# Expert attention: VectorE folds the third pair's exponentials into GpSimd's sum ahead of the products by ones

### Which function is being tuned?

```python
def _expert(x, Wqkv, bqkv, Wo, bo, g1, be1, W1, bf1, W2, bf2, g2, be2):
    ...
    attn = jax.nn.softmax(jnp.einsum('bhqd,bhkd->bhqk', q * scale, k), axis=-1)
    ctx = jnp.einsum('bhqk,bhkd->bhqd', attn, v).transpose(0, 2, 1, 3).reshape(b, s, d)
    ctx = ctx @ Wo.T + bo
    x = _layernorm(x + ctx, g1, be1)
    h = jax.nn.gelu(x @ W1.T + bf1, approximate=False)
    h = jax.nn.gelu(h @ W2.T + bf2, approximate=False)
    return _layernorm(x + h, g2, be2)
```

### What was edited?

VectorE gets `fold`: for each of the four heads it adds the exponentials of pair 2 (`prob[0]`) into `acc`. It comes ahead of the last maximum of the chunk in a group 0 (in a chunk alone in its segment, behind it), and behind `mix` of group 0 for a group 1. TensorE multiplies the new `acc` by ones where it multiplied pair 2 before, behind the group's last scores, and the products by ones between the scores of pair 3 are gone. ScalarE waits for the fold before it writes the next group's pair 0 into the same buffer.

```diff
@@ -1085,7 +1085,7 @@
         st_done, st_read, pv_done = s.sem("st_done"), s.sem("st_read"), s.sem("pv_done")
         rden_ready, ctx_ready, o_done, o_read = (s.sem(n) for n in ("rden_ready", "ctx_ready", "o_done", "o_read"))
         bn1_step, mv1_ready, xb_ready, ln1_step, x1_ready = (s.sem(n) for n in ("bn1_step", "mv1_ready", "xb_ready", "ln1_step", "x1_ready"))
-        acc_ready, acc_used = s.sem("acc_ready"), s.sem("acc_used")
+        acc_ready, acc_used, folded = s.sem("acc_ready"), s.sem("acc_used"), s.sem("folded")
         x1t_done, x1t_ready, h_done, h_ready = (s.sem(n) for n in ("x1t_done", "x1t_ready", "h_done", "h_ready"))
         z_done, z_read, hg_ready, y2_ready = (s.sem(n) for n in ("z_done", "z_read", "hg_ready", "y2_ready"))
         bn2_step, mv2_ready, ln2_step, y_ready, ys_out = (s.sem(n) for n in ("bn2_step", "mv2_ready", "ln2_step", "y_ready", "ys_out"))
@@ -1337,6 +1337,13 @@
                 v.scalar_tensor_tensor(out=mpad[:, h % HG, :, KR + 1], in0=mx[:, h % 2], scalar=-1.0,
                                        in1=mpad[:, h % HG, :, KR].bitcast(F32), op0=ALU.mult, op1=ALU.subtract).then_inc(mneg_ready, 1)
 
+            def fold(j, s, g, w):
+                unit = (s + j) * G + g
+                for x in range(HG):
+                    v.wait_ge(acc_ready, unit * HG + x + 1)
+                    v.wait_ge(st_read, unit * ST + MT + HG * (CP - 2) + x + 1)
+                    v.tensor_tensor(acc[:, x, :, 0:w * P], acc[:, x, :, 0:w * P], prob[:, 0, x, :, 0:w * P], ALU.add).then_inc(folded, 1)
+
             def mix(j, s, g, w):
                 v.wait_ge(pv_done, (s + j) * G + g + 1)
                 v.reciprocal(rden[:, g, 0:w * P], ps[:, 6 + g, QB:QB + w * P]).then_inc(rden_ready, 1)
@@ -1401,13 +1408,18 @@
                     if more and j > 0:
                         q_low(j + 1, s)
                     for h in range(HG + 1 if j == 0 else HG, H):
+                        if h == H - 1 and (j > 0 or more):
+                            fold(j, s, 0, width_of(j, c, w))
                         maximum(j, s, h, width_of(j, c, w))
                         if j > 0 and h == H - 2:
                             first_norm(j - 1, s, QT)
+                    if j == 0 and not more:
+                        fold(j, s, 0, width_of(j, c, w))
                     if more:
                         for h in range(HG):
                             maximum(j + 1, s, h)
                     mix(j, s, 0, width_of(j, c, w))
+                    fold(j, s, 1, width_of(j, c, w))
                 prepare(e * B + b + 1, s + c, c, w, s)
                 for j in range(c - 1):
                     second_stats(s + j, c - 1 - j, s + max(j - 1, 0) + 1)
@@ -1461,6 +1473,8 @@
                     a.wait_ge(st_done, at + x + 1)
                     if i == 2:
                         a.wait_ge(acc_ready, ((s + j) * G + g) * HG + x + 1)
+                    if i == 0 and j + g > 0:
+                        a.wait_ge(folded, ((s + j) * G + g - 1) * HG + x + 1)
                     a.activation(prob[:, i % 2, x, :, 0:w * P], ps[:, 4 + x % 2, :].rearrange("p (c n) -> p c n", n=QB)[:, :, 0:w * P], ACT.Exp, scale=SCALE).then_inc(st_read, 1)
 
             def prepare(seg, s):
@@ -1596,7 +1610,7 @@
 
             def first_sums(j, s, g, c, w):
                 if c == 0:
-                    pe.wait_ge(acc_ready, ((s + j) * G + g + 1) * HG)
+                    pe.wait_ge(folded, ((s + j) * G + g + 1) * HG)
                 for x in range(HG):
                     mm = pe.matmul(ps[DH * x:DH * (x + 1), 6 + g, QB:QB + w * P], ones[:, 0:DH], acc[:, x, c, 0:w * P], start=False, stop=False)
                 if c == 1:
@@ -1636,12 +1650,8 @@
                         late.pop(0)()
                     if i > 0:
                         values(j, s, g, i - 1, 1, w)
-                    if i == CP - 1:
-                        first_sums(j, s, g, 0, w)
                     step()
                     scores_by_key(j, s, g, i, 3, w)
-                    if i == CP - 1:
-                        first_sums(j, s, g, 1, w)
                     step()
                     if i == 0:
                         hooks.get("first pair", nothing)()
@@ -1655,10 +1665,10 @@
                 for turn in turns[:1]:
                     turn()
                 values(j, s, g, CP - 1, 0, w)
-                sums(j, s, g, CP - 2, 0, w)
+                first_sums(j, s, g, 0, w)
                 for turn in turns[1:]:
                     turn()
-                sums(j, s, g, CP - 2, 1, w)
+                first_sums(j, s, g, 1, w)
                 values(j, s, g, CP - 1, 1, w)
 
             def turns_of(j, s, g):
```

### What does the profiler show before the change?

The page is one execution under the profiler, slowest core; times in us unless marked ns, Lnnn a source line. Parts: engine busy times, 40 slices in busy tenths (PEclk is TensorE's granted clock), DMA queues, the critical chain, the costliest instruction groups (busy, mean ns, idle before and its releaser), DMA issues. The chain is left out here.

```text
span 2511.4 us, 35474 instructions
## 1 busy us (share of the span) xinstructions
PE 2057.6 (82%) x12042; PEld 1335.1 (53%) x12043; DVE 1155.8 (46%) x2085; ACT 764.1 (30%) x1438; POOL 601.5 (24%) x607
## 2 busy tenths in 40 slices
PE   7997574269979989989998997889899988781968
PEld 4543243136555755655666665556556656551753
DVE  4434675244366354444635434354544343434453
ACT  1211210033334344333434332243443343220302
POOL 0000211311333153313323231132433132215000
PEclk9997796579899999898989977899997987785989
DMA  7000000333330302232321223323112313333000
GB/s 318 1 0 6 23 0 20 95 90 79 73 82 14 83 28 56 74 81 58 90 59 46 57 76 79 87 63 79 28 43 65 103 48 85 79 88 93 1 10 34
DMA packets 98205, 156.87 MB, mean 62 GB/s; under 512 B 20481, under 2 KB 50209, under 8 KB 95841
## 3 DMA queue, kind: packets, MB, share of 16 engines
q1 hardware_dynamic: 92976, 138.84, 21.1%
q0 software_dynamic: 4912, 14.42, 1.7%
HBM read 51.75 MB, written 29.10 MB: 32 GB/s over the span
## 5 line engine op out<-in xcount | busy, mean ns | idle before, releaser
L1332 DVE TENSOR_REDUCE moe_mx<-moe_banks 128x1 f32<-128x1024 f32 x348 | 415.6, 1219 | 311.9 <-PE moe_banks L1554 283.6
L1464 ACT ACTIVATE moe_prob<-moe_banks 128x512 f32<-128x512 f32 (+1 forms) x736 | 374.3, 531 | 365.7 <-PE moe_banks L1577 350.6
L1577 PE MATMUL moe_banks<-moe_qs,moe_ks 98*128 98x256 f32 (+1 forms) x1472 | 342.5, 339 | 57.5 <-ACT moe_prob L1464 38.9
L1577 PEld LDWEIGHTS moe_banks<-moe_qs,moe_ks 98*128 98x128 f32 x1472 | 266.6, 222 | 195.7 <-ACT moe_prob L1464 101.8
L1554 PE MATMUL moe_banks<-moe_ks,moe_qs 96*128 96x512 f32 x696 | 293.2, 508 | 66.0 <-DMA moe_qs<-moe_qlo 39.4
L1260 POOL TENSOR_TENSOR moe_acc<-moe_prob 128x512 f32<-128x512 f32 (+1 forms) x184 | 202.6, 1123 | 544.9 <-ACT moe_prob L1464 540.7
L1587 PE MATMUL moe_banks<-moe_prob,moe_val 128*32 128x256 f32 (+1 forms) x2944 | 239.8, 403 | 1.1
L1554 PEld LDWEIGHTS moe_banks<-moe_ks,moe_qs 96*128 96x128 f32 x696 | 128.9, 215 | 160.1 <-DVE moe_mx L1332 60.8
L1712 PE MATMUL moe_banks<-experts_xt,moe_wkv 128*128 128x512 f32 x272 | 136.4, 638 | 63.9 <-DMA moe_bv<-in_moe_bv 63.9
L1361 DVE SCALAR_TENSOR_TENSOR moe_klo<-moe_banks,moe_bk,moe_khi 128x512 fp32r<-128x512 f32 x68 | 51.0, 751 | 265.5 <-ACT moe_khi L1470 265.1
L1523 PE MATMUL moe_banks<-moe_w,moe_ht 128*128 128x256 f32 x624 | 163.5, 390 | 0.0
(11 more groups left out here) (370 smaller groups left out, 2611.3 us busy)
## 6 DMA issues: line engine op xcount, KB each, us to landing
moe_ks<-moe_khi SPq DMA_DIRECT2D x272, 128.0 KB, 2.4
moe_ks<-moe_klo SPq DMA_DIRECT2D x136, 128.0 KB, 2.4
slots<-early_zeros SPq DMA_DIRECT2D x16, 1024.0 KB, 25.0
moe_w<-in_moe_w SPq DMA_DIRECT2D x16, 1024.0 KB, 6.5
moe_qs<-moe_qhi SPq DMA_DIRECT2D x192, 64.0 KB, 2.0
moe_xq<-slots SPq DMA_DIRECT2D x24, 256.0 KB, 2.9
moe_qs<-moe_qlo SPq DMA_DIRECT2D x96, 64.0 KB, 2.0
slots<-moe_x POOLq DMA_DIRECT2D x23, 256.0 KB, 3.0
```

The lines of the kernel that those rows point to most:

```text
L1332: v.tensor_reduce(mx[:, h % 2, t:t + 1], ps[:, 2 * t:2 * t + 2, :].rearrange("p a n -> p (a n)"), AX, ALU.max)\
L1464: a.activation(prob[:, i % 2, x, :, 0:w * P], ps[:, 4 + x % 2, :].rearrange("p (c n) -> p c n", n=QB)[:, :, 0:w * P], ACT.Exp, scale=SCALE ...
L1577: mm = pe.matmul(ps[:, 4 + x % 2, c * QB:c * QB + w * P], ks[:, HG * g + x, (2 * i + c) * P:(2 * i + c + 1) * P], qs[:, j % 2, HG * g + x, ...
```

### How fast was the old version?

| | before |
|---|---|
| median of 3 runs | 2512.38 us (2511.95 to 2521.03) |
| profiled execution, its time and its span | 2513.0 us, 2511.4 us |
| TensorE (PE) busy | 2057.6 us, 82% |
| weight loads (PEld) busy | 1335.1 us, 53% |
| VectorE (DVE) busy | 1155.8 us, 46% |
| ScalarE (ACT) busy | 764.1 us, 30% |
| GpSimd (POOL) busy | 601.5 us, 24% |
| mean granted TensorE clock | 0.865 |

### What did the forecast say?

It took TensorE to bound the kernel where the change acts. Terms 16 + 5 + 8 - 8 - 4 = 17 us off, up to 51 with more VectorE slack; it took 22 us, so 2490 us, between 2467 and 2514.

### Did it help?

The kernel now needs 2.5% more time.

The changed kernel takes 2577.09 us (2565.27 to 2583.78, 4 runs), the kernel before 2512.16 us (2503.24 to 2521.03, 4 runs): a ratio of 1.0253, 95% interval 1.0201 to 1.0306. It is 2.5% slower, outside the range that was forecast and on the other side.

A forecast was written before the change was run, and what follows sets the result against it.

The forecast's parts named there:

- The removed work: Products by ones on TensorE: 1.1 us less work in each of 46 groups, about 51 us in all, not all coming back.
- 16 us in segments of one chunk: Gain from 9 chunks alone in their segment, 9 x (1.1 + 0.7) us.
- 5 + 8 = 13 us in longer ones: Gains: 5 us in second groups of 7 last chunks, 8 us in the first group of 7 earlier chunks.
- a wait for the last exponential: Products moved behind the last exponential leave TensorE waiting for ScalarE; without score steps between pairs, 0.7 of 1.1 us kept.
- the 0.34 us: Wait of TensorE for ScalarE said to exist already, ahead of a batch of 0.65 us.
- The cost at the last maximum: First group of 7 last chunks, additions ahead of the maximum: no gain, perhaps 1 us lost, 4 us with narrow chunks.
- An addition was priced at 0.69 us: VectorE's four additions of 128x512 per group were put at 0.69 us each, 2.8 us.
- The wait for the additions themselves: Groups ahead of another chunk: additions end at 943.7, TensorE wants them at about 941.7; 1.2 us lost in 7, 8 us.
- The way to the other side that it named: VectorE's additions wait for GpSimd's, delaying maxima: 2 us more in each of 21 groups, 2530 us; slower had chance 0.08.

### Why was the prediction wrong?

The main cause: in the first group of each chunk of a longer segment, VectorE's four additions stand ahead of the chunk's last maximum, and TensorE needs that maximum at the group's end. It pauses there, and behind the longer of these pauses its products run at the lower clock. The additions alone, put at these places in the kernel before and read by nobody, made it 2.3% slower (2575.58 us, where the kernel before took 2522.4); the same additions behind the last maximum left it at 0.9969 of its time (2515.29 us beside 2516.39, interval 0.9928 to 1.0010). In the traces the six segments with several chunks went from 846 to 927 us with the change, the ten with one chunk from 883 to 867.

- **The removed work was sized right.** The prediction took 51 us off TensorE for products by ones. They were busy 103.3 us before and 54.8 us after, 48 us less.
- **What of it comes back was put too high.** The prediction kept 16 us in segments of one chunk and 5 + 8 = 13 us in longer ones; it counted 9 and 7 segments, the trace has 10 and 6, one of them with three chunks. With those products left out and no additions made, the kernel took 2504.47 us, and with the rest of the products in their old place 2504.77: ratios of 0.9953 and 0.9939, 12 to 15 us. The 16 us are there: the ten segments of one chunk took 867 us in the changed kernel, 16 less. The 13 us are not: with the products left out and nothing moved, the longer segments took 846 us as before. The reason given, a wait for the last exponential, came true as a wait (13.0 us ahead of the values instead of 1.1) but does not explain it, since with the products in their old place that wait is absent and the time the same. The row it was read from showed no such wait either: the 0.34 us are idle time of the weight loads, and the row of the products themselves has none. What showed instead was the clock: its median was 0.853 and 0.851 in the ten runs of each of the two kernels, 0.860 in the 19 of the kernel before. In one trace TensorE, with 51.5 us less to do for the products by ones, was busy just 9 us less. That the clock took the rest is read from these numbers, not shown by an experiment, and why it fell stays open.
- **The cost at the last maximum was seen and far too small; this is the step that failed.** The prediction gave "perhaps 1 us lost" in the first groups of last chunks and a gain in those of earlier chunks, 4 us against and 8 us for. With the additions alone, TensorE waited 2.1 us in the first group of each longer segment, 4.1 us in the one middle chunk and up to 5.3 us in the first groups of last chunks; its waits for the last maximum went from 7.0 to 35.1 us. No row stood behind that 1 us, and there was no slack: before, TensorE came for the result within about a microsecond either way (waits of 0.41 to 1.32 us in eight groups; at 733.19 us it came 0.66 us after it).
- **An addition was priced at 0.69 us.** It took 0.895 us for 128x512 on average, and at a group's end where GpSimd worked on a norm four of them took 4.68 us, where four that began clear of GpSimd's two-input operations took 2.50. The Trainium skill, "SBUF — State Buffer", section "Who interferes with whom", says that a VectorE instruction with two inputs in SBUF contends with a GpSimd instruction that reads SBUF. The trace agrees: the four additions ran 4.68 us beside GpSimd's 1.28 and 1.51 us operations, and a kernel with one-input reductions in their place had GpSimd's additions back at 1124 ns from 1146. With the reductions, 2.45 us for four, TensorE's wait in the first groups of the six longer segments fell from 2.1 us to 0.2 in five and 1.3 in one; in last chunks of two tiles it stayed at 4.3 us of 5.3. How much of the loss in time that makes is open: with the reductions the ratio was 1.0111, with the additions 1.0231, and the intervals overlap.
- **The clock was left out of the sum.** The forecast added waits only. With the additions alone TensorE's idle time grew by 24 us and its busy time by 32 us for the same instructions, at a clock of 0.851. In the changed kernel a pause of 2.03 us ahead of the transposes was followed by windows at 0.50 from 742 to 760 us. So a wait cost more than its length, but at no fixed rate: with the reductions in place of the additions it was 7 us idle and 47 us busy, and with the additions' results unread, against the kernel without additions, 29 and 9 us. The Trainium skill, "TensorE: Matmul & The Clock Gate", section "HAM oscillation — how this bites in real kernels", describes waits of TensorE that put the work behind them at the lower clock. The trace agrees in part: in the changed kernel the transposes behind 8 of the 14 waits for the maxima took 1.08 or 1.09 us, behind 2 they took 0.75 and 0.95 us, and behind 4, three of them of 2.03 us, the usual 0.64 or 0.65.
- **The wait for the additions themselves was about right where it was priced.** For second groups ahead of another chunk the forecast had TensorE come 2 us before the additions end; in the changed kernel its products waited 1.7 to 1.8 us in four such groups, 7 us in all where 8 were counted (the end it read as 942.8 us is 942.87 in the rows, which changes nothing). The other 16 of its 23.3 us of waits stood elsewhere, up to 3.2 us in the first groups of last chunks, which the forecast had at "perhaps 1 us lost" for everything. With the additions' results unread the ratio fell from 1.0253 to 1.0165, about 22 us for all groups.
- **The way to the other side that it named was half of what happened.** It said that VectorE's additions wait for GpSimd's and delay the maxima, with 2 us lost in each of 21 groups, 2530 us. It came through those maxima, at 2577 us, but not through a wait for GpSimd: in the first groups of longer segments VectorE was idle at most 0.4 us ahead of its additions. Its price had no term for the clock, and the chance of 0.08 for slower was low.

In sum: 12 to 15 us gained from the products, 53 to 58 us lost to the additions' presence on VectorE, about 22 us lost to TensorE's wait for them; together 60 to 68 us slower, measured 65. With the 53 us the terms are steps from one kernel to the next, so that they must come near the whole; the 58 us are measured apart from it, in the kernel before.

### What carries over to other kernels?

An engine that is busy half of the time can still have no slack at one place: before work is given to it, look at the instruction that stands behind the new work in its order, at who needs its result, and at how early it comes now. Let the result that the bounding engine needs go first and the new work after it; here one step of order took the additions alone from a ratio of 1.0231 to 0.9969, 2.6% of the time. The changed kernel itself, its additions in that order and read by TensorE, was not run. On TensorE, price a new pause above its length, as the clock can fall behind it, and don't count removed products at full value: here 48 us of them gave back 12 to 15.

### What did the runs show of the hardware that was not expected?

The lower clock could outlast the pause ahead of it by far. Behind one pause of 2.03 us TensorE ran at 0.50 from 742 to 760 us though it was busy in 18.00 of these 18 us, and the clock was back at 1.00 only at 770; behind another pause, of 5.29 us with only the additions added, it was back within 5 us:

```profile
983.00:988.00 5.00, 4.71 (x33) 2.44 (x33) 0.23 (x1) 1.58 (x3) 1.49 (x2) 0.56 0.00 0
988.00:993.00 5.00, 4.39 (x38) 2.34 (x38) 2.18 (x2) 3.33 (x7) 2.39 (x2) 1.00 0.00 0
```

The Trainium skill, "TensorE: Matmul & The Clock Gate", section "What's actually happening", says that activity releases the throttle; in the first of these stretches nearly full busy time by the records did not, for some 28 us.

A tiny VectorE operation can be drawn out as much as a large one: the second half of a maximum's entry, 128x2 elements and 0.16 us as a rule, took 1.27 us when it began together with GpSimd's multiplication of 1.26 us at 981.96, and the transposes of TensorE waited for just that result. The kernel before has such cases too, up to 1.248 us, so they are no product of the additions; what draws them out was not tested.
